# Attention: where the first half of the next pair's value products stands in TensorE's order

## The chip, the cores and the metric

The kernel runs on one core of a Trainium2 chip. The metric is the device time of one execution in microseconds (us). The engines are PE (TensorE: matmuls, with PEld for its weight loads), DVE (VectorE), ACT (ScalarE), POOL (GpSimd) and SP, which issues DMAs. Each engine runs its own instructions in order and waits for the others on semaphores.

## The reference

An early fusion model embeds 32 images of 96 x 96 (a convolution and a deformable convolution, 36 tokens of 192 channels each) and 32 texts of 128 tokens (a lookup), and puts one transformer block behind them. A sequence has 36 + 128 = 164 tokens. The block, in the notation of the reference, with the sizes of this case:

```python
h  = tokens                                  # (32, 164, 192)
xn = layernorm(h)
q, k, v = xn @ Wq + bq, xn @ Wk + bk, xn @ Wv + bv   # 12 heads of 16
s  = q @ k.T * 16 ** -0.5, local window of 64 tokens to either side
h  = h + softmax(s) @ v @ Wo + bo
out = kan(kan(layernorm(h)))                 # two spline layers, hidden size 512
```

The change is inside the attention: the products `xn @ Wv`, here called values.

## The kernel before

The program has stages one after the other: stem, offsets, sampling, deformable convolution, attention (`attend_phase`), splines (`spline_phase`). The attention works on 16 pairs `t` of sequences; a pair has two halves `i`, one for each sequence, numbered `a = 2t + i`. The order of work is written out by hand for each engine, in a function `pair` of PE, one of DVE and one of ACT.

In half `a`, PE makes two things side by side. For the sequence `a` itself it makes the scores by key (`keys_scores`, two chunks c = 0, 1, tile `scores_by_key`), which ACT exponentiates (`expo`), and then the mix of values with these probabilities (`mix`, two chunks). For the next sequence `a + 1` it makes the scores by query in four blocks q = 0 to 3 (`queries_scores`, tile `scores_by_query`), which serve only to find the maxima: DVE reduces each block (`maximum`, line 1021), and the next block overwrites the same tile, so that block q + 1 waits for the maximum of block q. After the fourth, DVE copies the maxima (line 1028), PE transposes them (`turn_max`, line 1384), ACT copies them (`high`, line 1171), DVE makes a low part of them (line 1035), and the next half's `keys_scores` subtracts them with its last matmuls (line 1374).

Around that lie the output projection of the sequence before (`project_out`, line 1408) and, for the next pair, the layer norm on DVE (`norm_in`, lines 668 to 674, before the first maximum of the second half; `norm_out`, lines 681 to 686, before its fourth), the transposition of its tokens, and its projections: queries and keys in the first half, values in the second half. `values(i)` (lines 1308 to 1318) makes ten matmuls, five for each of two groups of 82 tokens, into a bank of PSUM, and ACT copies the result out (line 1177).

Such intermediate results share two banks of PSUM (`xb`). Each use of a bank has a number k; even numbers go to bank 0 and odd ones to bank 1, and `claim` waits until the use before on that bank has been emptied. In the second half of a pair the uses are: bank 0 the last key projection (10), the first half of the values (12), the second half (14); bank 1 the output projection (11), the mix (13), the maxima (15).

PE's order in the second half (i = 1, with a next pair) is: `keys_scores` 0, a `read` that waits until the key projections have been emptied, block 0, `project_out`; block 1; `keys_scores` 1, block 2, `values(0)`, `mix` 0; block 3; `mix` 1, `values(1)`, `turn_max`.

Of the kernel before, what the change touches and what calls it, by code (L numbers as in the profile page):

```python
# [814 lines left out]
def attend_phase(nc, c, front, a, vis_scr, txt_scr, h_scr, w_raw, w1_in, total_scr, rec_scr):  # L815
# [14 lines left out]
    with ExitStack() as stack:  # L830
# [53 lines left out]
        X, Q, K_, V = (1, 2), (3, 4, 5), (8, 9, 10), (12, 14)  # L884
# [6 lines left out]
        def use(t, k):  # L891

            n = len(START["X"] + START["Q"] + START["K"] + START["V"]) // 2 - k % 2 + NX // 2 * t + k // 2
            if isinstance(t, int):
                n += t == 0 and k < Y[k % 2]
                past = [j for j in range(NX) if j not in Y] if t == PAIRS else SKIPPED if t == PAIRS - 1 else []
                n -= sum(j < k and j % 2 == k % 2 for j in past)
                n -= sum(j % 2 == k % 2 for j in SKIPPED) if t == PAIRS else 0
            return k % 2, n

        def start(k):
            return k % 2, k // 2
# [366 lines left out]
        def _(pe):  # L1269
            def claim(at):  # L1270

                bank, c = at
                if not (isinstance(c, int) and c == 0):
                    pe.wait_ge(emptied[bank], c)
                return bank

            def read(*at):

                for bank, c in at:
                    pe.wait_ge(emptied[bank], c + 1)  # L1280

            def keep_going(n, spare):

                for _ in range(n):
                    nc.tensor.matmul(spare, wqh[:, 0, 0:P], wkh[:, 0, :], start=True, stop=True)
# [22 lines left out]
            def values(i, at):  # L1308
                bank = claim(at)
                for n in range(2):  # L1310
                    cols = slice((2 * i + n) * ROWS, (2 * i + n + 1) * ROWS)
                    y = xb[0:ROWS, bank, n * D:(n + 1) * D]
                    nc.tensor.matmul(y, xh[:, cols], wvh[:, 0, :], start=True, stop=False)
                    nc.tensor.matmul(y, xh[:, cols], wvl[:, 0, :], start=False, stop=False)
                    nc.tensor.matmul(y, xl[:, cols], wvh[:, 0, :], start=False, stop=False)
                    nc.tensor.matmul(y, xr[:, cols], wvh[:, 1, :], start=False, stop=False)
                    last = nc.tensor.matmul(y, xe[0:D1 + 2, cols], wvl[0:D1 + 2, 1, :], start=False, stop=True)
                last.then_inc(filled[bank], 1)

            def queries_scores(a, u, i, q, first=False):  # L1320

                n, h = divmod(q, 2)
                if not (first and q == 0):
                    pe.wait_ge(maxed, 4 * a + q)
                for g in range(HG):
                    for k in (k1[u], k2[u]):
                        for j in range(2):
                            r = slice(64 * h + 32 * j, 64 * h + 32 * j + 32)
                            nc.tensor.matmul(sc[0:ROWS, j, g * SPAN:(g + 1) * SPAN],  # L1329
                                             q1[u][r, g, i * TOK + n * ROWS:i * TOK + (n + 1) * ROWS],  # L1330
                                             k[r, g, i * TOK + FROM[n]:i * TOK + FROM[n] + SPAN],
                                             start=(g == 0 and k is k1[u]), stop=False)
                add_mask(sc, n, [(2 * h + j, j) for j in range(2)], True).then_inc(by_query, 1)
# [22 lines left out]
            def keys_scores(a, u, i, c, most, first=False):  # L1356

                if not (first and c == 0):
                    pe.wait_ge(exped, 2 * a + c)
                for g in range(HG):  # L1360
                    for k in (k1[u], k2[u]):
                        for j in range(4):
                            r = slice(32 * j, 32 * j + 32)
                            nc.tensor.matmul(tp[0:ROWS, j, g * SPAN:(g + 1) * SPAN],
                                             k[r, g, i * TOK + c * ROWS:i * TOK + (c + 1) * ROWS],
                                             q1[u][r, g, i * TOK + FROM[c]:i * TOK + FROM[c] + SPAN],
                                             start=(g == 0 and k is k1[u]), stop=False)
                add_mask(tp, c, [(j, j) for j in range(4)], False)
                if c == 0:
                    read(most)  # L1370
                for g in range(HG):
                    for j in range(4):
                        r = slice(32 * j, 32 * j + 32)
                        last = nc.tensor.matmul(tp[0:ROWS, j, g * SPAN:(g + 1) * SPAN], pickr[r, g, :],  # L1374
                                                mT[r, FROM[c]:FROM[c] + SPAN],
                                                start=False, stop=(g == HG - 1))
                last.then_inc(by_key, 1)
# [35 lines left out]
            def finish(t, a, u):  # L1413

                pe.wait_ge(maxed, 4 * a + 4)
                front.turn(nc, pe, sc, 0, True)
                for c in range(2):
                    keys_scores(a, u, 1, c, use(t, MAX[0]))
                for c in range(2):
                    mix(a, u, 1, c, use(t, MIX_LAST[1]))  # L1420
                project_out(a - 2, 1, use(t, Y_LAST[1]))
                keep_going(20, tp[:, 0, 0:HG * P])

            def pair(tt, u, first=False, more=True):
                t = 2 * tt + u
                v = 1 - u
                for i in range(2):
                    a = 2 * t + i
                    w = u if i == 0 else v
                    nxt = i == 0 or more  # L1430
                    if i == 1 and not more:
                        finish(t, a, u)
                        continue
                    for q in range(4):
                        if q % 2 == 0:
                            most = use(t, MAX[0]) if i == 1 else start(START["MAX"]) if first else use(t - 1, MAX[1])
                            keys_scores(a, u, i, q // 2, most, first and i == 0)
                        if q == 0 and i == 1 and more:
                            read(use(t, K_[1]), use(t, K_[2]))
                        if first and q == 1 and i == 0:  # L1440
                            keep_going(18, xb[:, claim(use(t, X[0])), 0:HG * P])
                        if nxt:
                            queries_scores(a + 1, w, 1 - i, q)
                        if q == 0 and not first:
                            project_out(a - 2, i, use(t, Y[i]))
                        if q == 1 and i == 0 and more:
                            for j in range(2):
                                turn_x(t + 1, j, use(t, X[j]))
                        if q == 2:
                            if i == 0:  # L1450
                                if more:
                                    read(use(t, X[0]), use(t, X[1]))
                                    for g in range(2):
                                        project(wqh, wql, g, use(t, Q[g]))
                            else:
                                if more:
                                    values(0, use(t, V[0]))
                                mix(a, u, i, 0, use(t, MIX[i]))
                    if i == 0:
                        if more:  # L1460
                            project(wqh, wql, 2, use(t, Q[2]))
                        read(*(start(START["V"][j]) if first else use(t - 1, V[j]) for j in range(2)))
                        for c in range(2):
                            mix(a, u, i, c, use(t, MIX[i]))
                    else:
                        mix(a, u, i, 1, use(t, MIX[i]))
                        if more:
                            values(1, use(t, V[1]))
                    if nxt:
                        turn_max(a + 1, use(t, MAX[i]))  # L1470
                    if i == 0 and more:
                        for g in range(HG):
                            project(wkh, wkl, g, use(t, K_[g]))
# [607 lines left out]
```

## Time and profile before

| | us |
|---|---|
| median of 3 runs | 2420.39 |
| lowest and highest run | 2416.43, 2442.93 |
| profiled execution | 2428.08 |
| its span, first to last instruction | 2426.4 |

The attention stage lies between some 335 and 875 us of the span. In the profile, a line of a timeline has the start, the time from the first start to the last end, the engine, the line of the kernel, the operation and its tiles (what is written, an arrow, what is read), and in square brackets how long the engine had stood idle before it and which work ended that wait. PE's matmuls are pipelined, so that the next one starts some 0.07 us before the end that is stamped on the one before. The granted clock is the share of TensorE's full speed, 1.00 or 0.50 at any moment; a table of stretches shows its mean.

### The profile page before, as it was taken

What the parts mean: (1) busy time and instruction counts of PE and PEld (TensorE: products, weight loads), DVE (VectorE), ACT (ScalarE), POOL (GpSimd) and SP (SyncE); (2) the same over time, 40 slices, a digit from 0 to 9 for tenths busy, and PEclk for the clock granted to TensorE, in tenths of its full rate; (3) what the DMA queues carried; (4) which work ended last, traced back from release to release, by engine and by line L of the source; (5) the groups of instructions that cost most, each with busy time, mean ns of one, the idle gap of its engine ahead of it and who ended that gap; (6) DMA issues with size and microseconds to landing.
All of it is one profiled execution on the core that took longest, in us unless ns stands there. A gap on an engine that the chain in (4) does not pass through costs nothing.

```text
span 2426.4 us, 48738 instructions
## 1 busy us (share of the span) xinstructions
PE 2315.3 (95%) x19971; PEld 2159.5 (89%) x19971; DVE 1877.9 (77%) x2364; ACT 1396.8 (58%) x1391; POOL 230.6 (10%) x133
## 2 busy tenths in 40 slices
PE   7699989999999889999999999989999999999999
PEld 6366877777777779999999999989999999999999
DVE  8699755665665578676776766689999999999995
ACT  5589113434443473543534435488888888888881
POOL 5422000000000012121211211000000000000000
PEclk9799998988998889999999999999999999999999
DMA  7556141111111100000000000120000000000000
GB/s 242 155 147 155 55 146 32 47 42 41 48 44 38 45 22 20 26 19 26 18 17 26 19 21 29 70 78 23 23 23 23 23 23 23 23 23 23 23 18 10
DMA packets 99326, 115.82 MB, mean 48 GB/s; under 512 B 15271, under 2 KB 90551, under 8 KB 98487
## 3 DMA queue, kind: packets, MB, share of 16 engines
q1 hardware_dynamic: 79087, 89.38, 12.1%
q10 hardware_dynamic: 16520, 14.34, 2.0%
q0 software_dynamic: 3616, 10.54, 1.7%
q8 instruction: 87, 1.43, 0.3%
q14 instruction: 16, 0.13, 0.0%
HBM read 83.36 MB, written 30.86 MB: 47 GB/s over the span
## 4 chain that ended last, share of the span: by engine, by line
PE 63%; issue 0%; DVE 0%
PE spline_acc L1915 27%; PE spline_acc L1888 10%; PE spline_acc L1887 10%; PE spline_acc L1889 9%; PE spline_acc L1909 5%; PE spline_acc L1911 2%; PE spline_xT L764 0%; DVE spline_f L1664 0%; DVE spline_weights_low L1647 0%; DVE spline_x L1734 0%; DVE spline_x L1737 0%
## 5 line engine op out<-in xcount | busy, mean ns | idle before, releaser
L1915 PE MATMUL spline_acc<-spline_weights,spline_f 128*128 128x192 f32 x3936 | 672.1, 328 | 0.0
L1915 PEld LDWEIGHTS spline_acc<-spline_weights,spline_f 128*128 128x128 f32 x3936 | 637.3, 190 | 0.0
L1887 PE MATMUL spline_acc<-spline_f,spline_weights_high 128*128 128x328 f32 x1536 | 480.4, 313 | 2.5 <-DVE spline_weights_low L1647 2.5
L1888 PE MATMUL spline_acc<-spline_f,spline_weights_high 128*128 128x328 f32 x1536 | 481.2, 313 | 0.0
L1889 PE MATMUL spline_acc<-spline_f,spline_weights_low 128*128 128x328 f32 x1536 | 477.6, 311 | 0.0
L1887 PEld LDWEIGHTS spline_acc<-spline_f,spline_weights_high 128*128 128x128 f32 x1536 | 289.0, 188 | 2.8 <-DVE spline_weights_low L1647 2.8
L1889 PEld LDWEIGHTS spline_acc<-spline_f,spline_weights_low 128*128 128x128 f32 x1536 | 289.3, 188 | 0.0
L1888 PEld LDWEIGHTS spline_acc<-spline_f,spline_weights_high 128*128 128x128 f32 x1536 | 289.2, 188 | 0.0
L1909 PE MATMUL spline_acc<-spline_weights_split,spline_f_high 128*128 128x384 f32 x656 | 218.2, 389 | 8.2 <-issue 8.2
L1664 DVE SCALAR_TENSOR_TENSOR spline_f<-spline_front 128x984 fp32r<-128x984 f32 x128 | 145.5, 1177 | 100.2 <-PE spline_acc L1889 94.9
L1021 DVE TENSOR_REDUCE attend_max<-scores_by_query 82x6 f32<-82x876 f32 x128 | 136.3, 1065 | 57.0 <-PE scores_by_query L1352 56.1
L1817 ACT ACTIVATE spline_hid<-spline_acc 128x328 f32<-128x328 f32 x64 | 28.1, 445 | 243.5 <-PE spline_acc L1889 243.5
L1911 PE MATMUL spline_acc<-spline_weights_split,spline_f_low 128*128 128x192 f32 x656 | 164.6, 251 | 0.0
L1194 ACT ACTIVATE attend_probs<-scores_by_key 82x1752 f32<-82x1752 f32 x64 | 104.3, 1629 | 93.5 <-PE scores_by_key L1374 93.5
L1664 DVE SCALAR_TENSOR_TENSOR spline_f<-spline_n,spline_a 128x984 fp32r<-128x984 f32 x64 | 75.5, 1180 | 99.6 <-PE spline_acc L1889 98.7
L1675 DVE SCALAR_TENSOR_TENSOR spline_f<-spline_front 128x1536 f32<-128x1536 f32 x84 | 146.9, 1749 | 0.0
L1675 DVE SCALAR_TENSOR_TENSOR spline_f<-spline_n,spline_b 128x1536 f32<-128x1536 f32 x80 | 139.9, 1749 | 0.0
L1909 PEld LDWEIGHTS spline_acc<-spline_weights_split,spline_f_high 128*128 128x128 f32 x656 | 124.0, 189 | 8.5 <-issue 8.5
L1911 PEld LDWEIGHTS spline_acc<-spline_weights_split,spline_f_low 128*128 128x128 f32 x656 | 125.7, 192 | 0.0
L574 ACT ACTIVATE spline_front<-spline_front,pixel_neg 120x576 f32<-120x576 f32 x160 | 109.7, 763 | 21.1 <-DMA spline_front<-pos_scr 19.8
L1329 PEld LDWEIGHTS scores_by_query<-attend_k,attend_q 32*82 32x82 f32 x1536 | 70.9, 157 | 40.8 <-DVE attend_max L1021 24.9
L1782 ACT ACTIVATE spline_s<-spline_xn,spline_offset 128x512 f32<-128x512 f32 x160 | 101.9, 707 | 7.8 <-DMA spline_xn<-hid_scr 6.3
(229 smaller groups left out, 4288.9 us busy)
## 6 DMA issues: line engine op xcount, KB each, us to landing
spline_front<-pos_scr SPq DMA_DIRECT2D x32, 540.0 KB, 4.3
hid_scr<-spline_hid SPq DMA_DIRECT2D x64, 164.0 KB, 1.8
spline_xn<-hid_scr SPq DMA_DIRECT2D x41, 256.0 KB, 3.1
attend_spread<-rec_scr SPq DMA_DIRECT2D x128, 61.5 KB, 2.1
pix_scr<-spline_front SPq DMA_DIRECT2D x32, 225.0 KB
spline_weights_raw<-w SPq DMA_DIRECT2D x1, 6144.0 KB, 21.6
spline_weights<-w SPq DMA_DIRECT2D x4, 1536.0 KB, 6.0
spline_x<-h_scr SPq DMA_DIRECT2D x41, 96.0 KB, 1.9
```

What stands on the lines that cost most here:

```text
L574: nc.scalar.activation(dy[u][0:PIXC, part, :].rearrange("p (k n) -> p k n", k=TAPS), p[:, 0], ACT.Abs, bias=neg[0:PIXC, part:part + 1])
L1021: nc.vector.tensor_reduce(mx[0:ROWS, n, 2 * h:2 * h + 2, 0:HG], sc[0:ROWS, :, 0:SW].rearrange("p j (g n) -> p j g n", n=SPAN), AX_X, ALU.m ...
L1194: nc.scalar.activation(prT[0:ROWS, c, :, FROM[c]:FROM[c] + SPAN].rearrange("p (j g) n -> p j g n", j=4), tp[0:ROWS, :, 0:SW].rearrange("p ...
L1664: nc.vector.scalar_tensor_tensor(f[j % RING][:, part * HC:(part + 1) * HC], n_[u][:, cols], MAGIC + i, v[:, cols], ALU.is_equal, ALU.mult) ...
L1675: nc.vector.scalar_tensor_tensor(dst[:], n, MAGIC + i, v, ALU.is_equal, ALU.mult).then_inc(f_ready, 1)
L1782: nc.scalar.activation(dst[:, r * HID:(r + 1) * HID].rearrange("p (c n) -> p c n", c=CH), x2[u], ACT.Identity, bias=bias2[:, r:r + 1], sca ...
L1887: nc.tensor.matmul(z, high, x_high, start=start, stop=False)
L1888: nc.tensor.matmul(z, high, x_low, start=False, stop=False)
L1889: last = nc.tensor.matmul(z, low, x_high, start=False, stop=stop)
L1909: nc.tensor.matmul(acc2[:, u, 0:2 * D], f_high[i][:, cols], w2_split[:, i, r].rearrange("p s o -> p (s o)"), start=start, stop=False)
L1911: last = nc.tensor.matmul(z, f_low[i][:, cols], w2_split[:, i, r, 0, :], start=False, stop=False)
L1915: last = nc.tensor.matmul(z, f_rest[i][:, cols], w2[:, i, r, :], start=False, stop=stop)
```

## The change

In the second half of a pair that has a next pair, the first half of the next pair's values is issued by PE after the output projection and ahead of the second block of scores by query, instead of after the third block and ahead of the first mix. The orders of DVE, ACT, POOL and SP stay as they are, and so do the banks and the numbers of their uses.

```diff
                         if first and q == 1 and i == 0:
                             keep_going(18, xb[:, claim(use(t, X[0])), 0:HG * P])
+                        if q == 1 and i == 1 and more:
+                            values(0, use(t, V[0]))
                         if nxt:
                             queries_scores(a + 1, w, 1 - i, q)
                         if q == 0 and not first:
@@
                             else:
-                                if more:
-                                    values(0, use(t, V[0]))
                                 mix(a, u, i, 0, use(t, MIX[i]))
```

## Rows read from the trace of the kernel before

**Rows 1.** The page, part 1: busy time of each engine, share, instructions.
```profile
PE 2315.3 (95%) x19971; PEld 2159.5 (89%) x19971; DVE 1877.9 (77%) x2364; ACT 1396.8 (58%) x1391; POOL 230.6 (10%) x133
```

**Rows 2.** Table of stretches, five of thirteen pairs: length, busy time, PEclk, DMA.
```profile
core 0: us, PE busy (x) PEld busy (x) DVE busy (x) ACT busy (x) POOL busy (x), PEclk, DMA share, GB/s
...
502.81:537.76 34.95, 32.52 (x518) 27.69 (x518) 19.71 (x43) 12.91 (x19) 1.00 (x2) 0.80 0.14 40
537.76:573.90 36.14, 32.73 (x519) 27.70 (x519) 20.03 (x44) 12.92 (x19) 1.00 (x2) 0.81 0.12 38
...
632.39:661.61 29.22, 27.13 (x518) 23.16 (x519) 19.57 (x44) 12.91 (x19) 1.00 (x2) 1.00 0.17 47
661.61:694.96 33.35, 31.47 (x518) 26.54 (x519) 19.78 (x44) 12.92 (x19) 0.99 (x2) 0.85 0.14 41
...
754.16:790.39 36.23, 34.64 (x518) 28.93 (x519) 19.66 (x44) 12.90 (x19) 1.01 (x2) 0.76 0.13 37
```

**Rows 3.** Table of stretches around two falls of the clock (PEclk).
```profile
661.61:664.57 2.96, 2.69 (x85) 2.48 (x86) 1.50 (x3) 1.16 (x1) 0.00 (x1) 1.00 0.35 107
664.57:674.81 10.24, 10.24 (x136) 8.33 (x138) 5.10 (x13) 2.22 (x5) 0.00 (x0) 0.50 0.11 37
754.16:756.73 2.57, 2.30 (x80) 2.15 (x82) 1.48 (x2) 0.77 (x1) 0.01 (x1) 1.00 0.17 50
756.73:773.80 17.07, 17.07 (x186) 13.88 (x184) 6.53 (x15) 4.24 (x6) 0.00 (x0) 0.50 0.15 45
```

**Rows 4.** PE's waits from 400 to 830: total, times, longest.
```profile
PE scores_by_query L1329 <- DVE attend_max L1021: 12.0, 27, 0.9
...
PE attend_spare L1301 <- DVE attend_x_rest L1044: 4.4, 3, 1.9
```

**Rows 5.** Timeline of PE in the second half of one pair: start, length, work.
```profile
629.57 2.18 PE L1408 MATMUL attend_spare<-attend_wo,attend_oT 128*82 128x192 f32 x12
632.39 0.66 PE L1329 MATMUL scores_by_query<-attend_k,attend_q 32*82 32x146 f32 x12 [0.64 <-DVE attend_max L1021]
632.83 0.30 PE L1364 MATMUL scores_by_key<-attend_q,attend_k 32*82 32x146 f32 x2
632.89 0.28 PE L1352 MATMUL scores_by_query<-window_mask_r,window_piece_r 32*82 32x96 f32 x4
...
634.41 0.66 PE L1329 MATMUL scores_by_query<-attend_k,attend_q 32*82 32x146 f32 x12 [0.27 <-DVE attend_max L1021]
...
635.21 0.32 PE L1313 MATMUL attend_spare<-attend_wv_high,attend_x_high 128*82 128x192 f32 x1
...
636.27 1.04 PE L1396 MATMUL attend_spare<-attend_probs,attend_v 82*32 82x164 f32 x24
637.24 0.66 PE L1329 MATMUL scores_by_query<-attend_k,attend_q 32*82 32x146 f32 x12
...
639.88 0.31 PE L1384 MATMUL attend_spare<-identity_all,attend_max 82*128 82x82 f32 x2
...
641.24 0.45 PE L1374 MATMUL scores_by_key<-attend_max_split,attend_pick_r 32*82 32x146 f32 x12 [0.25 <-DVE attend_max_split L1035]
```

**Rows 6.** Timeline of DVE in the same half.
```profile
631.26 1.07 DVE L1021 TENSOR_REDUCE attend_max<-scores_by_query 82x6 f32<-82x876 f32 x1
...
633.29 1.07 DVE L1021 TENSOR_REDUCE attend_max<-scores_by_query 82x6 f32<-82x876 f32 x1 [0.50 <-PE scores_by_query L1352]
635.32 1.07 DVE L1021 TENSOR_REDUCE attend_max<-scores_by_query 82x6 f32<-82x876 f32 x1 [0.96 <-PE scores_by_query L1352]
...
638.24 1.06 DVE L1021 TENSOR_REDUCE attend_max<-scores_by_query 82x6 f32<-82x876 f32 x1
639.34 0.17 DVE L1028 COPY attend_max<-attend_max 82x24 f32<-82x24 f32 x1
640.80 0.38 DVE L1035 SCALAR_TENSOR_TENSOR attend_max_split<-attend_max_high,attend_minus_low,attend_spare 128x164 fp32r<-128x164 f32 x1 [1.29 <-ACT attend_max_high L1171]
```

**Rows 7.** Timeline of ACT in the same half.
```profile
639.06 0.58 ACT L1187 ACTIVATE attend_mixed<-attend_spare 128x492 f32<-128x492 f32 x1 [2.19 <-PE attend_spare L1396]
640.08 0.49 ACT L1177 ACTIVATE attend_v<-attend_spare 82x384 f32<-82x384 f32 x1 [0.45 <-PE attend_spare L1317]
640.47 0.29 ACT L1171 ACTIVATE attend_max_high<-attend_spare 128x164 fp32r<-128x164 f32 x1
```

## The prediction

> **What bounds the kernel now.** I read the page first, part 1, to see which engine can set the end: PE is busy 95% of the span, the next engine, DVE, 77% [rows 1]. So only time in which PE stands still, or runs at its lower clock, can be won. The change touches nothing outside the attention stage, so I cut that stage into its pairs with the table of stretches, from the second score block of one second half to that of the next: thirteen stretches between 414.80 and 819.31 us. The reader is to see two kinds [rows 2]. An undisturbed pair takes 29.22 us with a granted clock of 1.00. Four of the thirteen took 33.35 to 36.23 us at a mean clock of 0.76 to 0.85, with the same instructions (518 or 519 matmuls). The clock has two levels, 2.4 and 1.2 GHz, and one fall to the lower one costs 33.35 - 29.22 = 4.1, 36.23 - 29.22 = 7.0, 34.95 - 29.22 = 5.7 or 36.14 - 29.22 = 6.9 us, 5.9 in the mean. This is more than any single wait in a pair.
>
> Then I looked at where the falls begin. Two of the four begin in the place that the change touches: the second block of scores starts at 661.61 and at 754.16, and 2.96 and 2.57 us later the clock goes to 0.50, for 10.24 and 17.07 us [rows 3]. What PE did just before: the wait for the first maximum, then score blocks (32-row matmuls), a shorter wait, and score blocks again. The other two follow a wait of PE at the query projection (three such waits, 4.4 us together, the longest 1.9), in the first half of a pair, which the change does not touch [rows 4].
>
> Last come the waits: between 400 and 830 us PE stood 12.0 us, in 27 waits, before score blocks for a maximum of DVE [rows 4], and the timelines of PE, DVE and ACT of one undisturbed pair show how these hang together [rows 5 to 7].
>
> **The change, part by part.** It removes and adds no instruction: ten matmuls (`values(0)`, here V0) leave the place between the third score block and the first value mix, and stand between the output projection and the second score block. This happens in 15 of the 16 pairs. No DMA is issued with it, and no new wait is added: its bank was emptied of the last key projection, which `read` at line 1440 has already waited for ahead of the first block. ACT's emptying of V0 stands where it stood, behind the second exponential, so it is not late.
>
> *What V0 costs.* From its first matmul at 635.21 to the first mix matmul at 636.27: 1.06 us [rows 5].
>
> *What it covers.* The output projection begins at 629.57 and ends 2.18 later, at 631.75. The second block starts at 632.39 after 0.64 us idle [rows 5], because the first maximum ends at 631.26 + 1.07 = 632.33 [rows 6], DVE having normalised before it. V0 started at 631.68 (pipelined starts come 0.07 before the end stamped on the work before) ends its slot at 632.74. So the second block starts 632.74 - 632.39 = 0.35 us later than now. That is the price: the gap is smaller than what is put in it.
>
> *Where the delay goes.* From the second block on, DVE's maxima are a chain: 633.29, 635.32, then the normalisation, 638.24, and the copy, 639.34 to 639.51 [rows 6]. All move by 0.35: the copy ends at 639.86, and the transposition of the maxima can start at about 639.92 (0.06 after, as 632.33 to 632.39 shows), against 639.88 now [rows 5]: 0.04 later. PE itself would be there earlier. The third block, now at 634.41, starts at 634.76, the mix 0.80 later at 635.56, ending 0.97 on (636.27 to 637.24) at 636.53. The fourth block then waits for the third maximum (635.32 + 1.07 + 0.35 = 636.74) and starts at 636.79 instead of 637.24; with 639.88 - 637.24 = 2.64 for the rest PE arrives at 639.43. So PE, now the later one, becomes the earlier, and a new wait of about 0.5 us stands before the transposition and one of 0.26 before the fourth block.
>
> *What is won all the same.* The second mix and the second half of the values end 0.45 earlier. ACT now empties them at 639.06 and 640.08, and its copy of the transposed maxima stands behind, at 640.47, though its input was there at 639.88 + 0.31 = 640.19 [rows 5, 7]. With that queue gone the copy starts 0.03 after its input, 639.92 + 0.31 + 0.03 = 640.26: 0.21 earlier. DVE's split (640.80) and the score matmuls that wait 0.25 for it (641.24) follow at once [rows 5, 6]. So an undisturbed pair gains 0.21 us. The first pair has no output projection in this place and is left out; for the other 14 it makes 14 x 0.21 = 2.9 us. Where the clock is at its lower level PE takes longer and DVE does not, so there is hardly a gap to fill, and I count nothing there: the 2.9 stands for pairs at the high clock.
>
> *Bounds.* If the scores could start while V0 still runs, the 0.35 would vanish: the copy at 639.51, ACT's at 639.91, a gain of 0.56 a pair, 7.8 in all. If V0 at its new place were as slow as the twelve matmuls of the output projection ahead of it (2.18, so 1.82 for ten), the delay would be 1.11, the transposition at 640.68 and ACT's copy at 641.02: a loss of 0.55 a pair, 7.7 in all. I take 1.06, the block's own row with the same operands.
>
> Which of the two orders of start holds? The rows show that matmuls which stand later in the program can start first: key scores (L1364) at 632.83, ahead of a mask of the block before them (L1352) at 632.89 [rows 5]. The Trainium skill, "TensorE: Matmul & The Clock Gate", Part 3, under what overlaps and what doesn't, says that matmuls start and end strictly in program order. By that rule the delay is the full 0.35 and the gain 2.9; by the row it could reach 7.8. I keep 2.9, since blocks on all rows of the array, as V0 is, follow one another without overlap in these rows.
>
> *The clock.* The wait of 0.64 before the second block is replaced by full-height matmuls, and what idle time comes back (0.26 and 0.5) is split and lies between mixes and values. The stretch of idle time and scores after which the clock fell twice is no longer there. In the profiled execution this removes 4.1 + 7.0 = 11.1 us.
>
> **Sum.** Profiled execution: 2428.1 us (span 2426.4 and 1.7 around it), minus 2.9, minus 11.1: 2414.1. The median of the runs shown is 2420.4, 7.7 lower, which is about one fall (5.9); two of the four falls lie where the change helps, so I take half of the 7.7 off the clock's part: 11.1 - 3.9 = 7.2. That gives 2420.4 - 2.9 - 7.2 = 2410.3.
>
> **Rivals.**
> A. *Only the gap is filled, and the clock falls as often as before.* For it: eleven of the thirteen stretches passed the same gap without a fall, so the fall may hang on where a pair happens to stand; moving the pairs in time may only bring other falls. Against it: both falls came within 3 us of the start of the second block. Time: 2420.4 - 2.9 = 2417.5. The Trainium skill's page "TensorE: Matmul & The Clock Gate", section "Why this matters for your kernels", speaks for this rival: it warns of long idle gaps, and these are short ones. The trace does not bear it out here, with falls behind 0.6 us.
> B. *Slower: the clock falls elsewhere in the same half.* V0 no longer stands between the third block and the first mix, so from the second block to the fourth there are now only small matmuls (scores and mixes), with two waits of some 0.25 us. If the clock falls there, each fall costs 5.9. It decides from three falls on, where there were two: beyond that the 2.9 is spent. Two more than before: 2420.4 - 2.9 + 11.8 = 2429.3. Against it: mixes have stood beside score blocks all along, and no fall of the thirteen stretches begins behind them.
> C. *More falls go.* The wait at the query projection comes from DVE, which waits for a reciprocal whose sums leave after ACT's copy of the mix. That copy comes some 0.45 us earlier, so waits of up to 1.9 us shrink, and the two other falls (5.7 and 6.9) may go too: 2410.3 - 12.6 = 2397.7. Against it: 0.45 is a quarter of the longest wait.
>
> **Numbers.** Chances: forecast 0.43, A 0.27, B 0.15, C 0.12, anything else 0.03. The likeliest gives 2410. The range runs from just under C (2396) to B (2430), and so takes in the bounds of V0's cost around the forecast (2410.3 - 4.9 = 2405.4 to 2410.3 + 10.6 = 2420.9). The likeliest's own range is 2402 to 2418. A measurement of this kernel can tell about 1% (24 us) from no change. Faster by more than that needs a time under 2396, most of C or better: 0.1. Slower by more needs 24.2 + 2.9 = 27.1 us, five falls more than now: 0.03. Within 1%: 0.87.
>
> **What would show it.** Right: an undisturbed pair of about 29.0 us; no idle time between the output projection and V0, and a second block that starts about 0.35 later after the first maximum than now; a new wait of DVE's copy before the transposition; ACT's copy of the maxima no longer behind the values; no fall of the clock within 3 us of a second block. Wrong: an undisturbed pair of 29.22 or more (the chain of maxima took the whole delay); score matmuls that start before V0 ends (the larger gain); a lower clock that begins between the third and the fourth block (B), or as often as before in other places (A).

## The result, and the profile after

| | us |
|---|---|
| the changed kernel, median of 30 executions | 2439.22 (2423.28 to 2458.49) |
| the kernel before, beside it, median of 30 | 2422.19 (2408.13 to 2443.23) |
| ratio, with its 95% interval | 1.0068 (1.0046 to 1.0091) |
| profiled execution of the changed kernel, and its span | 2414.03, 2412.3 |

The change makes the kernel slower by 0.7%, 17 us, where 10 us less were forecast. A reader should note first that the profiled execution is no typical one: with 2414 us it is below all 30 timed ones. Its page looks like that of before [rows 1]:

```profile
span 2412.3 us, 48738 instructions
...
PE 2301.4 (95%) x19971; PEld 2151.7 (89%) x19971; DVE 1877.5 (78%) x2364; ACT 1396.7 (58%) x1391; POOL 240.0 (10%) x133
```

The second half of an undisturbed pair, PE's timeline, answers to [rows 5]:

```profile
621.16 2.18 PE L1408 MATMUL attend_spare<-attend_wo,attend_oT 128*82 128x192 f32 x12
623.04 0.39 PE L1313 MATMUL attend_spare<-attend_wv_high,attend_x_high 128*82 128x192 f32 x1
...
624.17 0.66 PE L1329 MATMUL scores_by_query<-attend_k,attend_q 32*82 32x146 f32 x12
624.61 0.30 PE L1364 MATMUL scores_by_key<-attend_q,attend_k 32*82 32x146 f32 x2
624.67 0.29 PE L1352 MATMUL scores_by_query<-window_mask_r,window_piece_r 32*82 32x96 f32 x4
...
626.20 0.66 PE L1329 MATMUL scores_by_query<-attend_k,attend_q 32*82 32x146 f32 x12 [0.27 <-DVE attend_max L1021]
...
626.99 1.04 PE L1396 MATMUL attend_spare<-attend_probs,attend_v 82*32 82x164 f32 x24
628.23 0.66 PE L1329 MATMUL scores_by_query<-attend_k,attend_q 32*82 32x146 f32 x12 [0.19 <-DVE attend_max L1021]
...
631.44 0.33 PE L1384 MATMUL attend_spare<-identity_all,attend_max 82*128 82x82 f32 x2 [0.41 <-DVE attend_max L1028]
```

The wait of 0.64 us before the second block is gone. From the start of the output projection to the second block it is now 3.01 us (621.16 to 624.17), against 2.82: a delay of 0.19. In its place stand two new waits, 0.19 before the fourth block and 0.41 before the transposition. ACT's copy of the maxima no longer stands behind its copy of the values, as in [rows 7]; it waits 0.26 for PE:

```profile
630.04 0.58 ACT L1187 ACTIVATE attend_mixed<-attend_spare 128x492 f32<-128x492 f32 x1 [2.07 <-PE attend_spare L1396]
631.07 0.49 ACT L1177 ACTIVATE attend_v<-attend_spare 82x384 f32<-82x384 f32 x1 [0.44 <-PE attend_spare L1317]
631.82 0.31 ACT L1171 ACTIVATE attend_max_high<-attend_spare 128x164 fp32r<-128x164 f32 x1 [0.26 <-PE attend_spare L1384]
```

Counted from the output projection it comes after 10.66 us instead of 10.90, 0.24 earlier. The table of stretches, cut at the start of the normalisation, shows what that makes of a pair, and what a fall of the clock does:

```profile
592.09:621.09 29.00, 27.14 (x522) 23.28 (x519) 19.66 (x45) 12.93 (x20) 1.00 (x1) 1.00 0.17 48
679.71:687.59 7.88, 7.42 (x152) 6.53 (x149) 5.91 (x19) 2.89 (x3) 1.00 (x1) 1.00 0.25 74
687.59:697.83 10.24, 10.24 (x117) 8.68 (x114) 4.33 (x9) 2.89 (x4) 0.00 (x0) 0.50 0.13 39
679.71:712.60 32.89, 31.47 (x522) 26.87 (x519) 19.60 (x45) 12.81 (x20) 1.00 (x1) 0.84 0.15 42
```

An undisturbed pair takes 29.00 us, 0.22 less than before [rows 2]. In the pair of the last three lines the clock falls after 7.88 us, at the end of the fourth block, and that pair takes 32.89: 3.9 more.

**The loss goes with the clock.** Every execution has its mean granted clock beside its time. The 32 executions of the changed kernel, the profiled one among them, lie on a line, with a spread of 3.7 us around it: 22.3 us for each 0.01 of mean clock. At 0.968 the line has 2427.5 us. Six executions of the kernel before at just that clock, in a later comparison, have 2429.6 in the mean. So at an equal clock the changed kernel is about 2 us faster, as the 0.22 a pair says. But its mean clock over the 32 is 0.9628, and that of 15 executions of before, in the same later comparison, 0.9702. On this line the difference of 0.0074 is worth 16.5 us of the 17. The line does not part a fall from the wait that may come ahead of it. The question is where the clock falls, and behind what.

### The profile page after: what moved, and what is told of

Its sections match the earlier page's. It is cut to its first block, busy times and chain, and to the rows that moved or that the text cites. A ratio compares the mean times of both kernels' runs of the same rounds, so it can differ in the third digit from the quotient of the medians.

```text
span 2412.3 us, 48738 instructions
## 1 busy us (share of the span) xinstructions
PE 2301.4 (95%) x19971; PEld 2151.7 (89%) x19971; DVE 1877.5 (78%) x2364; ACT 1396.7 (58%) x1391; POOL 240.0 (10%) x133
## 4 chain that ended last, share of the span: by engine, by line
PE 63%; issue 0%; DVE 0%
PE spline_acc L1915 27%; PE spline_acc L1888 10%; PE spline_acc L1887 10%; PE spline_acc L1889 9%; PE spline_acc L1909 5%; PE spline_acc L1911 2%; PE spline_xT L764 0%; DVE spline_f L1664 0%; DVE spline_weights_low L1647 0%; DVE spline_x L1734 0%; DVE spline_x L1737 0%
## 5 line engine op out<-in xcount | busy, mean ns | idle before, releaser
L551 DVE TENSOR_TENSOR hat_weights<-spline_front,spline_weights_raw 120x2880 f32<-120x2880 f32 x32 | 101.1, 3158 | 2.7 <-PE sample_acc L604 0.4
```

## The experiments

Three theories were set against each other. P: the clock falls behind the third block, where only scores and mixes are left. D: DVE's chain pays for the delayed block. R: the rhythm, the length of the pair alone. The first four kernels forced a fourth, S. In the diffs, `keep_going(3, ...)` makes three matmuls of 384 columns on all rows of the array whose result nobody reads.

**The kernel before, once more.** No edit.

> The kernel before, unchanged, to have the granted clock of each of its runs beside those of the changed kernel. The changed kernel's 32 executions lie on a line of 22 us for each 0.01 of mean granted clock, and 2427.5 us at 0.968, where the kernel before was profiled with 2428.1. Theory P (the clock falls more often, because between the third score block and the fourth only small matmuls are left): the median near 2422 goes with a mean clock near 0.970, against 0.964 of the changed kernel, and at an equal clock the two differ by less than 5 us. Rival D (the second block starts later and DVE's chain of maxima pays for it): the clocks are alike, and at an equal clock the kernel before is 15 us or more ahead.

Measured: 2436.53 us (12 executions) beside 2426.39 for the other 29 of the same kernel; ratio 1.0024 (0.9999 to 1.0049). This says how far twelve executions of one kernel can lie from others of it: 0.4%. A difference below that is not read as one here. The mean clocks, 0.9673 and 0.9706, go with the times, so rival D falls, with the line above.

**Full-height matmuls at the old place.**

```diff
                             else:
+                                if more:
+                                    keep_going(3, xb[:, claim(use(t, MIX[i])), 0:HG * P])
                                 mix(a, u, i, 0, use(t, MIX[i]))
```

> The changed kernel, and three matmuls of 384 columns on all rows, whose result nobody reads, between the third block and the first mix, where the values stood (0.19 us each by the row of such matmuls in the first pair, 0.56 in all; the waits before the fourth block, 0.19, and before the transposition of the maxima, 0.41, can hide them). Theory P: the falls that begin behind the third block go, the mean clock rises to 0.970 or more and the time falls to 2410 to 2422. Rival R (what matters is the rhythm, an undisturbed pair of 29.00 us instead of 29.22, so that falls come more often wherever the waits lie): the pair stays at 29.0, so the time stays at 2435 to 2445. Rival D: 2440 or more.

Measured: 2423.58 us, ratio 0.9993 (0.9961 to 1.0026). 0.56 us of work that nobody needs makes the changed kernel as fast as before again; no fall of its profile lies behind the third block in the twelve pairs of the table below. That is what P expected of the place, though P's number was a little lower. The undisturbed pair has not stayed at 29.0, as R took for its number, but has 29.10 us; so this run alone does not rule out R. Nor does it tell what in these matmuls holds the clock, their kind or that they leave less idle time: in an undisturbed pair of this profile PE no longer waits before the fourth block (581.77) or before the transposition (584.52).

**Full-height matmuls in the gap of the kernel before.**

```diff
+                        if q == 1 and i == 1 and more:
+                            keep_going(3, xb[:, claim(use(t, V[0])), 0:HG * P])
```

> The kernel before, and the same three matmuls ahead of the second block, in the wait of 0.6 us. The values stay between the third block and the first mix. Theory P: the falls that began within 3 us of the second block go, about two a run at 5.9 us each, so 2408 to 2416. Rival R: an undisturbed pair stays at 29.22, so the time stays at 2420 to 2424.

Measured: 2425.04 us, ratio 0.9985 (0.9957 to 1.0014). No fall of its profile begins behind the second block in the twelve pairs of the table below, nor any other; they took 350.9 us, against 375.5 in the first profile of the kernel before. But the rest of this execution was longer: the fourth pair began at 429.8 us instead of 412.0, and 1649.5 us instead of 1638.8 followed the fifteenth. The median does not show the 10 us that P expected, which lie at the very end of the interval. Inconclusive: what such falls cost the kernel before in a usual execution is not shown.

**Half of the values at each place.**

```diff
-            def values(i, at):
+            def values(i, at, part=(0, 1)):
                 bank = claim(at)
-                for n in range(2):
+                for n in part:
@@
-                last.then_inc(filled[bank], 1)
+                if 1 in part:
+                    last.then_inc(filled[bank], 1)
@@
+                        if q == 1 and i == 1 and more:
+                            values(0, use(t, V[0]), (0,))
@@
-                                    values(0, use(t, V[0]))
+                                    values(0, use(t, V[0]), (1,))
```

> Half of the ten matmuls (one group of 82 tokens, five matmuls, 0.5 us) ahead of the second block, in the wait of 0.6 us, and the other half between the third block and the first mix. No work is added. Theory P: full-height matmuls stand in both places, so falls of either kind become rare: 2406 to 2416. Rival R: by the length of an undisturbed pair alone, between the two kernels: 2422 to 2440. Rival D: the second block is not delayed, so like before: 2420 to 2424.

Measured: 2455.31 us, ratio 1.0109 (1.0072 to 1.0146): the slowest of all, and missed by every theory. Its two pairs without a wait for sums take 28.74 and 29.06 us; the first is the shortest so far. Its clock falls six times in twelve pairs, all at 18.7 to 20.6 us into a pair, in the first half of the next pair, which no edit has touched. PE's waits from 410 to 830 say before what, and answer to the second line of [rows 4]:

```profile
PE attend_spare L1301 <- DVE attend_x_rest L1044: 17.5, 11, 2.2
```

The query projection waits 11 times, 17.5 us in all, where it waited 3 times and 4.4 us before.

**What is late there.** DVE makes the low part of the tokens (L1044) behind a reciprocal (L1059) of the softmax sums of the second half. These sums go from ACT's copy of the mix to memory and back, in two DMAs of SP (L930 and L935), each waiting for the one before. Of the kernel before, one undisturbed round trip, from the timelines of ACT, SP and DVE (copy of the mix: [rows 7]):

```profile
633.02 0.27 ACTq L917 DMA_DIRECT2D h_scr<-attend_h  x1
...
641.88 0.31 ACTq L911 DMA_DIRECT2D attend_resid<-vis_scr  x1
...
639.71 0.51 SPq L930 DMA_DIRECT2D total_scr<-attend_mixed  x1
642.45 0.31 SPq L935 DMA_DIRECT2D deform_rows<-total_scr  x1
...
646.43 0.40 DVE L1059 RECIPROCAL attend_rec<-deform_rows 48x41 f32<-48x41 f32 x1
```

And of the changed kernel, in an execution of usual length (2438.57 us, told of below), from the timelines of ACT, SP, DVE and PE:

```profile
695.66 0.27 ACTq L917 DMA_DIRECT2D h_scr<-attend_h  x1
...
701.09 0.58 ACT L1187 ACTIVATE attend_mixed<-attend_spare 128x492 f32<-128x492 f32 x1 [2.07 <-PE attend_spare L1396]
...
704.28 0.31 ACTq L911 DMA_DIRECT2D attend_resid<-vis_scr  x1
...
701.74 0.51 SPq L930 DMA_DIRECT2D total_scr<-attend_mixed  x1
705.30 0.31 SPq L935 DMA_DIRECT2D deform_rows<-total_scr  x1
...
710.26 0.41 DVE L1059 RECIPROCAL attend_rec<-deform_rows 48x41 f32<-48x41 f32 x1 [1.34 <-DMA deform_rows<-total_scr]
...
711.65 0.39 PE L1301 MATMUL attend_spare<-attend_x_high,attend_wq_high 128*128 128x328 f32 x1 [1.62 <-DVE attend_x_rest L1044]
```

The way out takes 3.56 us instead of 2.74, and the reciprocal waits 1.34 us for the way back, until 710.26, 5.0 us after its issue. ACT's load of the residual rows (L911 to L913, three DMAs) is first issued 1.02 us before the way back (0.57 in the kernel before). Theory S: the sums meet this load; the shorter the half, the less slack they have; the reciprocal is late, the query projection waits, and the clock falls.

**The load issued later, in three kernels.** The residual rows are needed only in the next pair.

```diff
                     if i == 0:
-                        load(act, resid[u], resid_in[u], t)
                         if last:
@@
                     expo(2 * t + i, 1)
+                    if i == 0:
+                        load(act, resid[u], resid_in[u], t)
                     if more:
```

In the changed kernel:

> The changed kernel, with ACT's load of the residual rows (three DMAs) issued behind the second exponential of a pair's first half instead of behind the first. The profiles so far show that the softmax sums of the second half go out and come back by DMA while that load is under way, that the reciprocal of DVE then waits for them (5 of 14 pairs of the changed kernel's profile, up to 0.9 us, 3 of 15 before, and 12 of 13 where the values are halved, up to 1.9), that the query projection of PE waits behind the reciprocal, and that the clock falls there. Theory S (what the half gains makes the sums late, and the clock falls at the query projection): with the load out of the way the sums come 1 to 3 us earlier, the waits of the reciprocal go and so do the falls some 19 to 20 us into a pair: 2420 to 2430. Theory P (the falls behind the third block are what costs): those stay, so 2433 to 2442.

Measured: 2413.81 us (12 executions), ratio 0.9977 (0.9953 to 1.0001), against 2437.65 of the changed kernel in the same comparison. Of the changed kernel's twelve executions only two, 2411.14 and 2419.99, lie as low as 2420, where all twelve of this one lie (2405.82 to 2419.97). It falls out better than S expected. The same step, one pair's timelines of SP, ACT and DVE:

```profile
632.73 0.51 SPq L930 DMA_DIRECT2D total_scr<-attend_mixed  x1
636.16 0.31 SPq L935 DMA_DIRECT2D deform_rows<-total_scr  x1
...
640.56 0.31 ACTq L911 DMA_DIRECT2D attend_resid<-vis_scr  x1
...
639.82 0.40 DVE L1059 RECIPROCAL attend_rec<-deform_rows 48x41 f32<-48x41 f32 x1
```

The way out is as long as ever (3.43), but the reciprocal no longer waits, and the load is issued after it. What remains are two falls behind the third block.

With the halved values:

> The values halved over both places, and the same later load. Theory S: this kernel has the shortest undisturbed half (28.7 to 29.1 us a pair, where the clock holds) and the latest sums; its falls, seven of eight in the middle pairs at 18.7 to 20.6 us into a pair, go with the late sums: 2400 to 2412, from 2455. Theory P says nothing of falls at that place. Rival R (rhythm: a pair with a fall and one without add up to a length that repeats the fall): the falls stay, 2445 to 2460.

Measured: 2406.18 us, ratio 0.9943 (0.9914 to 0.9973), from 2455.31. The table of stretches, eleven pairs in one line:

```profile
420.03:736.95 316.92, 300.38 (x5702) 256.61 (x5699) 215.97 (x474) 142.37 (x210) 11.03 (x11) 1.00 0.17 48
```

28.81 us a pair, and the clock never falls in them. Rival R falls here: the kernel with the shortest pair is the fastest so far once the sums come in time. (What was expected speaks of seven falls of eight in the middle pairs; in the twelve pairs counted here there are six, all of that kind.)

In the kernel before:

> The kernel before with the same later load. Theory S: the waits of the reciprocal (3 of 15 in its profile, up to 1.6 us) and the falls at the query projection go (two in its profile, 5.7 and 6.9 us), those within 3 us of the second block stay: 2408 to 2418. If the load does not matter: 2422 to 2430.

Measured: 2423.76 us, ratio 1.0003 (0.9976 to 1.0030). S expected 10 us less; nothing is seen in the median, though no reciprocal waits in its profile and both of its falls begin behind the second block. Its mean granted clock over the twelve executions, 0.9718, is that of the 35 executions of before beside it, 0.9716. So either the falls behind late sums in the profile of before are no feature of its usual execution, or others come in their place; no run tells which.

**The changed kernel, three more times,** for where its clock falls.

> The changed kernel once more, to see where the clock falls in an execution of usual length, as its first profile (2414) is faster than all of its 30 timed runs. Theory S: most falls of the middle pairs begin 18 to 21 us into a pair, behind a wait of the reciprocal for the sums. Theory P: most begin 7 to 9 us into a pair, behind the third block.

Measured: 2437.65 us, ratio 1.0056 (1.0023 to 1.0090); its profile (2419.99 us) is again of a short execution.

> The changed kernel, one more profile, to see where the clock falls. Theory S: if this execution is of usual length (2430 to 2450) it has falls 18 to 21 us into a pair, behind a wait for the sums, besides those 7 to 9 us into a pair that the two shorter profiles (2414, 2420) show.

Measured: 2438.57 us. The table of stretches, with a pair whose sums were late but in which the clock held, two pairs with a fall, and the first fall itself:

```profile
508.85:538.71 29.86, 27.17 (x522) 23.29 (x519) 19.71 (x45) 12.93 (x20) 1.00 (x1) 1.00 0.16 46
...
692.12:727.47 35.35, 32.53 (x522) 27.68 (x519) 19.79 (x45) 12.63 (x20) 1.00 (x1) 0.81 0.14 39
727.47:763.90 36.43, 33.27 (x508) 28.41 (x507) 19.84 (x45) 12.46 (x19) 1.00 (x1) 0.77 0.15 38
...
692.12:712.56 20.44, 17.93 (x364) 15.65 (x362) 14.10 (x33) 8.62 (x11) 1.00 (x1) 1.00 0.18 53
712.56:726.21 13.65, 13.34 (x114) 10.76 (x112) 4.43 (x10) 3.56 (x8) 0.00 (x0) 0.50 0.09 21
```

The late sums cost 0.86 us a pair without a fall (29.86 against 29.00), and 6.4 and 7.4 with one. The fall at 712.56 comes 0.9 us after the wait at the query projection that is shown above.

> The changed kernel, one more profile, for the same reason and with the same expectation.

Measured: 2455.61 us. Of the four profiles of the changed kernel it has the most falls, eight, as the table below shows.

**Late sums alone.** In the kernel before, each load of the residual rows is made a second time, into a tile that nobody reads.

```diff
                         load(act, resid[u], resid_in[u], t)
+                        if not first:
+                            act.wait_ge(again_in, 48 * t)
+                        load(act, again, again_in, t)
```

> The kernel before, with the suspected cause alone: each load of the residual rows is made twice, the second time into a tile that nobody reads, so that the sums of the second half meet twice the traffic. PE's order is that of before. Theory S: the sums land later than the 3 of 15 of its profile, the reciprocal waits in most pairs for 1 to 3 us, the clock falls 18 to 21 us into a pair, and the time rises to 2445 or more. If late sums do not cost much: 2420 to 2430.

Measured: 2439.99 us, ratio 1.0073 (1.0043 to 1.0102): as slow as the changed kernel, with PE's order untouched, but 5 us short of what S expected. It is no clean proof: the reciprocal waited in three of the twelve halves only, and the three more issues also hold up ACT, whose copies stand behind them: the query projection waited ten times, seven of them for 0.5 to 1.0 us without a wait of the reciprocal. Three falls lie 20.6 to 21.9 us into a pair, each behind a wait of the reciprocal.

**Both remedies.** The three unread matmuls at the old place, and the later load.

> The changed kernel with both remedies: the three unread matmuls of 384 columns between the third block and the first mix, and the later load of the residual rows. Theory with both causes (falls behind the third block, two a run, and late sums): neither kind of fall is left in the middle pairs, 2400 to 2412, as with the halved values and the later load (2406). With the late sums as the only cause: like the later load alone, 2411 to 2418.

Measured: 2399.21 us (6 executions) beside 2427.85, ratio 0.9899 (0.9865 to 0.9932). A little below what was expected, and, by the intervals of the ratios, clearly below the later load alone (0.9977, from 0.9953): so both causes cost the changed kernel. Ten pairs in one line of the table of stretches:

```profile
448.53:739.52 290.99, 277.67 (x5214) 237.57 (x5211) 196.41 (x432) 128.02 (x191) 10.03 (x10) 1.00 0.17 47
```

The clock stays at 1.00 in all of them, at 29.10 us a pair. This version beats both kernels.

**All profiles in one table.** Falls in twelve pairs, the fourth to the fifteenth (from about 412 to 780 us), by how far into the pair (from the start of the normalisation) they begin, and the sums' round trip: the median time between SP's two issues and from the second issue to its landing, in the halves at the high clock, and the halves in which the reciprocal waited.

| kernel | this execution, us | falls at 5 to 6 | at 7 to 9 | at 18 to 22 | out, back, us | waits |
|---|---|---|---|---|---|---|
| before | 2428.1 | 2 | 0 | 2 | 2.8, 3.1 | 3 |
| before, again | 2448.9 | 3 | 0 | 2 | 2.8, 3.2 | 3 |
| changed | 2414.0 | 0 | 2 | 0 | 3.3, 3.4 | 4 |
| changed, again | 2420.0 | 0 | 2 | 0 | 3.4, 3.9 | 5 |
| changed, again 1 | 2438.6 | 0 | 3 | 4 | 3.6, 4.5 | 7 |
| changed, again 2 | 2455.6 | 0 | 4 | 4 | 3.5, 4.4 | 5 |
| before, gap filled | 2431.9 | 0 | 0 | 0 | 2.7, 3.2 | 0 |
| before, load doubled | 2439.8 | 2 | 0 | 3 | 2.9, 3.4 | 3 |
| changed, old place filled | 2427.1 | 0 | 0 | 2 | 2.9, 3.4 | 5 |
| halves | 2457.7 | 0 | 0 | 6 | 3.3, 4.8 | 10 |
| changed, late load | 2409.0 | 0 | 2 | 0 | 3.4, 1.6 | 0 |
| halves, late load | 2408.6 | 0 | 0 | 0 | 3.3, 1.5 | 0 |
| before, late load | 2424.5 | 2 | 0 | 0 | 2.7, 1.5 | 0 |
| changed, both remedies | 2407.9 | 0 | 0 | 0 | 2.9, 1.6 | 0 |

All 23 falls at 18 to 22 us follow a half in which the reciprocal waited for the sums. The later load also lets ACT's copies of the next tokens come earlier, but that is not what cures: in the nine profiles with one load at its old place, between 412 and 830 us, the query projection waited for L1044 in 48 halves, and these are exactly the 48 in which the reciprocal had waited for its DMA.

The way out shows what else is at work. ACT's store of the rows of the half before (L917) was issued 6.69 us before the sums' way out in the kernel before, and 6.08 in the changed one, in the two halves shown above; the way back could be issued 9.43 and 9.64 us after that store. In the thirteen profiles other than that with the load doubled, the median of this time lies between 9.3 and 9.6 us, over the halves whose store stood less than 7.2 us ahead. In seven halves of the kernel before, with and without the later load, all behind a fall of the clock, the store stood 9.5 us or more ahead, and there the way out took 1.7. So what the half gains ahead of the sums seems to be lost behind that store.

## Why the prediction was wrong

*The chain of the move was right.* The bottleneck, the gap of 0.64 us, the two new waits (0.41 and 0.19 measured, 0.5 and 0.26 forecast) and the gain behind ACT's copy (0.24 measured, 0.21 forecast) are there, and an undisturbed pair takes 29.00 us, "about 29.0".

*The delay was put too high, and the gain came out near by luck in part.* The second block is 0.19 later, not 0.35: the first matmul of V0 starts at 623.04, 0.30 before the end stamped on the projection, where I had let it start 0.07 before; from there to the second block it is 1.13 us instead of 1.06. So the reason given for keeping the order, that blocks on all rows do not overlap, is not borne out by the stamps. With a delay of 0.19 the same chain would gain 0.37 a pair. It gains 0.24, as the transposition starts 0.15 behind DVE's copy instead of 0.06, and it and the start of ACT's copy take 0.02 more each. On the order of starts the Trainium skill, "TensorE: Matmul & The Clock Gate", Part 3, has matmuls start in program order. The stamps here do not agree: the key scores at 624.61 start ahead of the mask at 624.67 that stands before them in the program, as in [rows 5]. The stamps alone do not tell in what order the array works.

*The step that failed is the clock.* "The stretch of idle time and scores after which the clock fell twice is no longer there" holds: none of the four profiles has a fall 5 to 6 us into a pair. But "this removes 4.1 + 7.0 = 11.1 us" does not follow, because falls came in two other places.

First, rival B: with V0 gone from between the third block and the first mix, the clock falls 7 to 9 us into a pair, two to four times in twelve pairs. Full-height matmuls at that place take these falls away, in the two profiles that have them. B's place was right; whether the small matmuls or the new waits between them let the clock fall there is not parted. Its price was too high (3.9 us a fall, not 5.9), its number of falls, four, at the upper end, and its chance of 0.15 too small. It had been waved off since mixes had stood beside score blocks all along; but V0 had stood between them.

Second, rival C with its sign turned. "That copy comes some 0.45 us earlier, so waits of up to 1.9 us shrink" took the start of the sums' way for its end. They start earlier within the half, and the round trip grows by more: 5.9 us in the median of the first profile (the median of each round trip's two parts together), 6.6 to 8.0 in the four of the changed kernel. So the reciprocal waits in 4 to 7 of twelve halves instead of 3, and in the twelve pairs four falls follow in each of the two longer executions, none in the two shorter ones. Issuing the load later takes 24 us off the changed kernel, more than the change had cost, and brings the halved one from 1.0109 to 0.9943 of the kernel before. That this load makes the sums late is shown by these two. The way out grew from 2.8 to 3.4 us as the store of L917 came to stand closer ahead of it; that it goes with this store is read from the traces, and no run moved the store.

*Rival A fell as well:* the falls left the old place for another, and the mean clock went down; the number of falls in these few profiles (4 and 5 before; 2, 2, 7 and 8 behind the change) would not decide it. The clock fell behind waits of 0.2 to 0.3 us (before the third and the fourth block, ahead of 687.59), and filling with matmuls that nobody reads held it. The Trainium skill, "TensorE: Matmul & The Clock Gate", section "Why this matters for your kernels", warns of long idle gaps; the waits ahead of this fall were 0.27 and 0.19 us.

*The range* ended at B alone. Both places together, at up to 4 falls each in the twelve pairs, were not among the cases.

## What to carry to other kernels

A move that fills one wait exposes what is waited for next: follow the shorter stretch to the next transfer that does not get shorter with it, and ask whether the slack of that transfer is still there. Where the clock can fall, ask of a matmul's old place what it kept alive there, as much as what it fills in the new one. A load that is needed only much later should not be issued in front of a round trip that an engine is about to wait for.

## What the runs showed that was not expected

Work that nobody reads can pay: 0.56 us of unread matmuls a pair, of which all but 0.1 is hidden in waits, is worth some 14 to 16 us of the changed kernel by the medians (2437.65 or 2439.22 to 2423.58, in different comparisons) and 0.8% on top of the later load (ratios 0.9977 and 0.9899 beside the kernel before).

Moving three DMA issues from behind one exponential to behind the next, some 5 us later, cut the way back of the sums to 1.6 us, where it had been between 3.4 and 4.5, and the changed kernel's time by 1%, without a change to what any engine computes. In the kernel before the same move changed the way back as much and the time by nothing that the executions show.

One profile of this kernel says little of its clock: four executions of the changed kernel have 2, 2, 7 and 8 falls in the same twelve pairs, and times from 2414 to 2456 us.
